# Gates computed as columns, sums and metric of batch 1 on ScalarE, and a reordered last body

### What does this kernel compute?

```python
mod = (_silu(c) @ wmod).reshape(c.shape[0], 6, 1, -1)
sa, ca, ga, sb, cb, gb = (mod[:, k] for k in range(6))
ga = (2 * (ga >= 0) - 1) * jnp.maximum(jnp.abs(ga), 0.25)     # gb the same
h = _layernorm(x) * (1 + ca) + sa
x = x + ga * attention(h)
h = _layernorm(x) * (1 + cb) + sb
x = x + gb * ffn(h)                                           # real(ifft(fft(h) @ w)) + bias

# attention, B, T, D = 2, 2048, 128, 8 heads of 16, window 64
q, v = relu(h @ enc_q), relu(h @ enc_v)
sig = q.mean(axis=1) + q[:, ::8].mean(axis=1) * 0.5
hid = gelu(sig @ w1 + b1)
metric = softplus(base + 0.1 * (hid @ w2 + b2))
dist = sqrt((diff * diff * metric).sum(-1) + 1e-8)            # to the 64 tokens before
infl = exp(-dist of the 32 nearest)
infl = infl / (infl.sum(-1) + 1e-8)
context = infl @ v_of_the_32 + (|q| > 0.2) * 0.1 * (q / |q|) @ (U[h] @ V[h])
out = (q * context) @ decoder
```

### Which lines change?

The gates: before, TensorE made them as rows on all 128 partitions (128x512), and ScalarE and VectorE applied absolute value, floor and sign to them in body 0. After, TensorE makes them as four columns, VectorE applies floor and sign to 128x4 in the head, GpSimd multiplies the identity by each column, and one product with a matrix of ones spreads them to rows, which ScalarE copies. The modulation of the second part also moves to the head. The strided sums of batch 1 and its metric go from VectorE to ScalarE. In the last body, the orders of TensorE, ScalarE, GpSimd and of VectorE's finish change: unit LAST - 2 (its residual, centred product, result) goes up by one group, the half denominator on ScalarE goes ahead of the last group's distance, the epsilon of the half denominator is put in by a TensorE product, and the turned last tokens (XTR) are made one body earlier.

```diff
 # TensorE
-            modulation(1)
             query_product(3)
+            modulation(1)
+            gate_products()      # pG[:, n] = wmod part @ silu_c, 4 columns
             hidden(0)
             metric(0)
             hebbian()
-            gate_rows()          # 128x512 from silu_rows
             pe.wait_ge(q2_ready, 1)
             scores(0)
             scores(1)
+            gate_rows()          # ones @ gate_diagonal, 128x512
             spectrum()
 # GpSimd
+            pool.wait_ge(gate_columns_ready, 1)
+            g.tensor_tensor(gate_diagonal[:], ident..., gate_columns[:]..., ALU.mult).then_inc(gate_diagonal_ready, 1)
 # VectorE, gates
-                dve.wait_ge(gate_abs_ready, 1)
-                v.tensor_scalar(gate_sign[:], bank[3][:, :]..., 0.0, 2.0, ALU.is_ge, ALU.mult)
-                then(v.tensor_scalar(gate_abs[:], gate_abs[:], 0.25, None, ALU.max))
-                v.scalar_tensor_tensor(gates[:], gate_sign[:], -1.0, gate_abs[:], ALU.add, ALU.mult)
+                dve.wait_ge(gate_product, 1)
+                v.tensor_scalar(gate_sign[:], pG, 0.0, 2.0, ALU.is_ge, ALU.mult)
+                then(v.tensor_scalar(gate_floor[:], pG, -1.0, 0.25, ALU.mult, ALU.max))
+                then(v.tensor_tensor(gate_floor[:], pG, gate_floor[:], ALU.max))
+                v.scalar_tensor_tensor(gate_columns[:]..., gate_sign[:], -1.0, gate_floor[:], ALU.add, ALU.mult)
 # VectorE, head
-            for w in range(UNITS):
-                strided(w)
+            strided(0)
             moments1(4)
+            strided(1)
+            moments1(5)
+            strided(2)
+            strided(3)
+            dve.wait_ge(mod_product, 2)
+            dve.wait_ge(gate_product, 1)
+            modulation(1)
+            gate_parts()
             minus_abs(0)
-            moments1(5)
+            moments1(6)
             metric(0)
             dve.wait_ge(metric_ready, 1)
             first_expand()
-            moments1(6)
             moments1(7)
 # VectorE, bodies
-                if i == 4:
-                    metric(1)
-                if i == 0:
-                    gate_parts()
-                    dve.wait_ge(mod_product, 2)
-                    modulation(1)
-                if i == 1:
-                    for w in range(UNITS, 2 * UNITS):
-                        strided(w)
 # ScalarE, new
+            def strided(w):      # called four times in body 1
+                act.wait_ge(q_ready, w + 1)
+                a.activation(strided_q[:]..., unit(Q, w)... [:, :, :, 7], ACT.Copy, accum_out=sums[...])
+            def metric(b):       # body 3, after softplus(1); five small activations
...
 # ScalarE, head
-            act.wait_ge(gate_product, 1)
-            a.activation(gate_abs[:], bank[3][:, :], ACT.Abs).then_inc(gate_abs_ready, 1)
+            act.wait_ge(gate_rows_product, 1)
+            a.activation(gates[:]..., bank[3][:, :], ACT.Copy).then_inc(gates_ready, 1)
 # ScalarE, last body
+                residual_t(LAST - 2)
                 ln_distance(n, 0)
...
-                act.wait_ge(xtr_product, 1)
-                a.activation(XTR..., pXTR, ACT.Copy).then_inc(xtr_copied, 1)      # now in body LAST - 1
                 left_out(n, 0)
                 scores(n + 2, 2)
-                residual_t(LAST - 2)
+                rstd(LAST - 2)
...
                 inverse_norm(LAST - 1)
+                normed_ff(LAST - 2)
                 denominator(LAST - 1)
-                weights_t(n, 0, LAST)
                 left_out(n + 1, 1)
                 scores(n + 3, 3)
-                rstd(LAST - 2)
+                weights_t(n, 0, LAST)
...
-                normed_ff(LAST - 2)
                 weights_t(n + 1, 1, LAST)
+                result(LAST - 2)
                 values(LAST)
                 query_norm(LAST)
                 left_out(n + 2, 2)
-                residual_t(LAST - 1)
+                denominator_half()
                 ln_distance(n + 3, 3)
                 distance(n + 3, 3)
                 decay(n + 3, 3)
+                residual_t(LAST - 1)
                 inverse_norm(LAST)
-                denominator_half()
-                result(LAST - 2)
                 weights_t(n + 2, 2, LAST)
 # GpSimd, last body
                 hebbian(LAST - 1)
-                refined(LAST - 1)
                 weigh(n + 1, 1)
                 distance(n + 2, 2)
+                refined(LAST - 1)
                 scaled(LAST - 1)
                 gated(LAST - 1)
-                gate(LAST)
                 weigh(n + 2, 2)
                 distance(n + 3, 3)
+                refined_half()
+                gate(LAST)
                 hebbian(LAST)
+                gated_half()
                 gate_product_half()
-                refined_half()
-                gated_half()
 # TensorE, last body
+                residual_t(LAST - 2)
+                weights_t(n - 1, 3)
                 scores(n + 2)
-                weights_t(n - 1, 3)
+                centred(LAST - 2)
                 values(LAST)
-                residual_t(LAST - 2)
-                turned_last()
                 scores(n + 3)
                 context(LAST - 1)
-                pe.wait_ge(xtr_copied, 1)
-                centred(LAST - 2)
                 weights_t(n, 0)
                 base(LAST - 2)
+                added(LAST - 2)
                 weights_t(n + 1, 1)
                 norms(LAST)
-                added(LAST - 2)
+                half_context(0)
                 residual_t(LAST - 1)
-                half_context(0)
+                earlier_sum()        # was the first part of earlier_product
                 weights_t(n + 2, 2)
-                earlier_product()
                 last_weights_t()
+                earlier_product()
                 half_context(1)
 # VectorE, finish
-                then(v.tensor_scalar(half_den[:, 1], pDh[1], 1e-8, None, ALU.add))
-                then(v.reciprocal(half_r[:, 1], half_den[:, 1]))
+                then(v.reciprocal(half_r[:, 1], pDh[1]))
...
-                finished(0)
-                finished(1).then_inc(last_out_ready, 1)
                 dve.wait_ge(half_context_ready, 2)
                 then(v.tensor_tensor(half_cr[:, 1], pCh[1], half_rr[:, 1], ALU.mult))
                 dve.wait_ge(qg_ready, 1)
                 v.tensor_tensor(half_o[:, 1], half_cr[:, 1], QG[:], ALU.add).then_inc(half_b_ready, 1)
+                finished(0)
                 residual(2)
                 residual(3)
...
                 moved(2).then_inc(last_stats_ready, 1)
+                finished(1).then_inc(last_out_ready, 1)
```

More of the change, by code:

```diff
@@ L113, in build @@
         silu_c = sb("silu_c", [P, 4, B])
-        silu_rows = sb("silu_rows", [P, B, P])
         mod = sb("mod", [P, 6, B])
         gates = sb("gates", [P, 2, B, D])
-        gate_abs = sb("gate_abs", [P, 2, B, D])
-        gate_sign = sb("gate_sign", [P, 2, B, D])
+        gate_floor = sb("gate_floor", [P, 2, B])
+        gate_sign = sb("gate_sign", [P, 2, B])
+        gate_columns = sb("gate_columns", [P, 2 * B])
+        gate_diagonal = sb("gate_diagonal", [P, 2 * B, D])
+        ones = sb("ones", [P, P])
+        strided_q = sb("strided_q", [P, UNIT // 8])
+        met1 = sb("met1", [P, 3])
         DEC = sb("DEC", [P, B, D])
@@ L174, in build @@
         QG = sb("QG", [P, HALF])
-        half_den = sb("half_den", [P, 2, HALF])
+        half_den = sb("half_den", [P, HALF])
         half_ln = sb("half_ln", [P, HALF])
@@ L215, in build @@
         pQ1 = [bank[6][:, :], bank[7][:, :], bank[6][:, :], bank[7][:, :]] + 4 * [bank[7][:, :]]
-        pmod = [bank[2][:, 0:4].rearrange("p (j b) -> p j b", b=B), bank[2][:, 8:12].rearrange("p (j b) -> p j b", b=B)]
+        pmod = [bank[2][:, 0:4].rearrange("p (j b) -> p j b", b=B), bank[3][:, 8:12].rearrange("p (j b) -> p j b", b=B)]
+        pG = bank[3][:, 0:2 * B].rearrange("p (j b) -> p j b", b=B)
         pF = bank[5][:, 0:D]
@@ L240, in build @@
         padded = sem("padded")
-        rows_ready = sem("rows_ready")
+        gate_columns_ready = sem("gate_columns_ready")
+        gate_diagonal_ready = sem("gate_diagonal_ready")
+        gate_rows_product = sem("gate_rows_product")
         strided_ready = sem("strided_ready")
@@ L251, in build @@
         consts_b_ready = sem("consts_b_ready")
-        gate_abs_ready = sem("gate_abs_ready")
         spectrum_product = sem("spectrum_product")
@@ L409, in _ @@
             g.memset(two[:], 2.0).then_inc(cleared, 1)
+            g.memset(ones[:], 1.0).then_inc(cleared, 1)
             def squares(w):
@@ L581, in refined_half @@
                 pool.wait_ge(half_r_ready, 1)
-                g.tensor_tensor(half_nd[:, 0], half_den[:, 0], half_r[:, 0], ALU.mult).then_inc(half_step, 1)
+                g.tensor_tensor(half_nd[:, 0], half_den[:], half_r[:, 0], ALU.mult).then_inc(half_step, 1)
                 pool.wait_ge(half_step, 1)
@@ L644, in _ @@
             r32 = NH * RANK
[L645 to L648, removed]
```

(113 more changed lines are left out.)

### What does the profiler show before the change?

One profiled execution on the slowest core, in us unless ns is written; L12 is line 12 of the kernel. 1 busy time (PEld: TensorE's weight loads), 2 busy tenths in 40 slices (PEclk: granted clock), 3 DMA queues, 4 the chain that ended last, 5 costly groups with the idle time before them and its releaser, 6 DMA issues.

```text
span 382.1 us, 14663 instructions
## 1 busy us (share of the span) xinstructions
PE 303.3 (79%) x4868; PEld 212.3 (56%) x4868; DVE 365.2 (96%) x3216; ACT 273.0 (71%) x753; POOL 264.6 (69%) x363
## 2 busy tenths in 40 slices
PE   2887688796997969787887879697878878798874
PEld 1465355564664646555555657465555555475653
DVE  5699989999999999999999999999999999999966
ACT  2745776679796877777786867777777869677761
POOL 4267798957685767769495867677694959676752
PEclk9968998899999999999999999999999999999886
DMA  8200000000000000000000000000000000000000
GB/s 283 103 2 3 2 2 4 2 3 1 18 3 15 3 17 3 16 2 16 3 3 16 3 17 3 15 4 14 4 16 2 3 16 3 15 3 17 2 15 29
DMA packets 4539, 6.71 MB, mean 18 GB/s; under 512 B 496, under 2 KB 2928, under 8 KB 4464
## 3 DMA queue, kind: packets, MB, share of 16 engines
q1 hardware_dynamic: 3600, 4.20, 3.3%
q10 hardware_dynamic: 864, 1.59, 1.1%
HBM read 3.68 MB, written 2.10 MB: 15 GB/s over the span
## 4 chain that ended last, share of the span: by engine, by line
DVE 76%; PE 3%; ACT 3%; issue 2%; POOL 1%; DVEq 0%; POOLq 0%; ACTq 0%
DVE R L1136 45%; DVE top L1133 22%; DVE first L1133 7%; PE bank L1445 1%; POOL Y L478 0%; PE bank L1440 0%; ACT Y L765 0%; ACT Y L771 0%; PE bank L1629 0%; PE bank L1589 0%; DVE half_r L1216 0%; PE bank L1418 0%; POOL W L490 0%; PE bank L1617 0%; ACT WT L790 0%
## 5 line engine op out<-in xcount | busy, mean ns | idle before, releaser
L1136 DVE MATCH_REPLACE8 R<-top,R 128x67 f32<-128x67 f32 x764 | 153.3, 211 | 0.0
L1133 DVE MAX8 top<-R 128x8 f32<-128x67 f32 x764 | 116.0, 212 | 0.0
L490 POOL TENSOR_TENSOR W<-Y,U 128x268 f32<-128x268 f32 x63 | 47.6, 755 | 83.2 <-issue 78.0
L1426 PE MATMUL bank<-CO,W 128*128 128x128 f32 x252 | 42.1, 291 | 47.8 <-POOL W L490 47.7
L472 POOL TENSOR_TENSOR A<-Q,HM 128x512 f32<-128x512 f32 x63 | 67.9, 1078 | 2.4 <-DVE MH L1063 1.9
L765 ACT ACTIVATE Y<-Y,eps 128x268 f32<-128x268 f32 x64 | 33.3, 521 | 39.3 <-POOL Y L478 39.1
L777 ACT ACTIVATE U<-R,eps 128x268 f32<-128x268 f32 x63 | 32.8, 521 | 38.0 <-DVE R L1136 37.8
L1426 PEld LDWEIGHTS bank<-CO,W 128*128 128x128 f32 x252 | 26.9, 142 | 57.8 <-POOL W L490 56.1
L1136 DVE MATCH_VALUE_LOAD R<-top,R 128x8 f32 x764 | 58.5, 77 | 0.0
L1136 DVE MATCH_REPLACE8 R<-first,S 128x67 f32<-128x67 f32 x256 | 51.4, 211 | 0.0
L1388 PEld LDWEIGHTS bank<-Q,A 128*32 128x32 f32 x2048 | 40.2, 113 | 13.3 <-issue 1.0
(11 more groups left out here) (196 smaller groups left out, 598.7 us busy)
## 6 DMA issues: line engine op xcount, KB each, us to landing
X<-x SPq DMA_DIRECT2D x8, 256.0 KB, 7.3
out<-OUT SPq DMA_DIRECT2D x14, 128.0 KB, 1.7
WE<-weights ACTq DMA_DIRECT2D x1, 369.5 KB, 6.0
WE<-weights ACTq DMA_DIRECT2D x1, 320.0 KB, 7.9
CO<-consts ACTq DMA_DIRECT2D x1, 320.0 KB, 8.8
CO<-consts ACTq DMA_DIRECT2D x1, 281.5 KB, 6.9
WE<-weights ACTq DMA_DIRECT2D x1, 193.0 KB, 3.9
out<-LOUT SPq DMA_DIRECT2D x1, 128.0 KB, 1.7
```

The source lines that it names most:

```text
L490: g.tensor_tensor(frame, Y[:, u % 2], U[:, u % 2], ALU.mult).then_inc(weights_ready, 1)
L1133: v.max(found[:, k], src[:, u % 2, k]).then_inc(top8_found, 1)
L1136: v.match_replace(R[:, u % 2, k], found[:, k], src[:, u % 2, k], TAKEN).then_inc(marked if r < ROUNDS - 1 else group_taken, 1)
L1426: last = t.transpose(pW[u % 2][:, k], W[:, u * GB + k], ident)
```

### How long did it take before?

| what | value |
|---|---|
| median of 3 runs | 383.78 us |
| profiled execution, its time | 383.94 us |
| profiled execution, its span | 382.1 us |
| VectorE (DVE) busy | 365.2 us, 96% of the span |
| TensorE (PE) busy | 303.3 us, 79% |
| ScalarE (ACT) busy | 273.0 us, 71% |
| GpSimd (POOL) busy | 264.6 us, 69% |
| chain of waits that ended last | DVE 76%, PE 3%, ACT 3% |
| DVE busy in 0 to 26.3 us (head) | 17.90 us |
| DVE busy in 26.3 to 370.0 us | 340.85 of 343.70 us |
| DVE busy in 370.0 to 382.1 us (tail) | 6.41 us |
| mean granted TensorE clock | 0.963 |

### What was predicted before the run?

VectorE was taken to bound the kernel, busy 340.85 of 343.70 us between first selection and tail. The terms summed as 383.8 - 5.0 (middle) + 0.5 (start) - 2.4 (tail) = 376.9 us, range 375.4 to 379.3.

### Did it help?

The edit saved 1.6% of the run time.

The changed kernel takes 378.3 us (median of 4 runs, 377.22 to 378.73) against 384.15 us of the kernel before beside it (383.43 to 384.53): a ratio of 0.984, with an interval of 0.982 to 0.986. That is 5.85 us less, where 6.9 had been forecast; the time lies inside the range given. The profiled execution took 378.4 us, with a span of 376.6 us.

The account below looks back on a forecast made before the run.

Parts of the forecast that it names:

- The gates: Middle of VectorE's work: gates computed as columns ahead of the first scores free 3.22 us between two groups of selection.
- The metric of batch 1: Middle of VectorE's work: its three operations leave VectorE, estimated at 1.0 us from the first one's 0.54 us.
- The four sums of batch 1: Middle of VectorE's work: the strided sums leave VectorE, about 0.8 us, since three of them took 0.61 us.
- The start: Head and first groups: first selection about when it was, then a 0.5 us stall for group 1's scores copied on ScalarE.
- The tail: Last body and finish: 2.4 us gained, from 1.6 at the transposes, 0.3 for a dropped addition, 0.5 for moved finishing operations.
- with that result moved up: Last body: with the ScalarE result earlier, the last transposes wait only for the third group's copy, gaining 1.6 us.
- The strongest way to the other side: First groups and last body: without the 3.2 us catch-up pause, late scores and decays lose 8 us, 385 us; slower 0.02.

### Why the time was inside the range and the tail was not as forecast

The forecast was 376.9 us, from three terms: 5.0 us out of the middle of VectorE's work, 0.5 us back at the start, 2.4 us out of the tail. Measured were 378.3 us against 384.15. The direction and its reason were right. The main cause is that VectorE, busy almost without a gap from the first selection to the last round, lost 6.1 us of other work there: that stretch went from 339.72 to 333.63 us, and with the whole last body and the finish left as they were before, the kernel took 378.58 us, the same as the changed one within the scatter. The middle gave 1.1 us more than forecast and the tail 2.4 us less, and the one error hid part of the other: with the middle as forecast the time would have come out at 379.3, the edge of the range.

**The gates.** They were forecast to free 3.22 us of the middle. The interval from their group of selection to the next fell from 8.42 to 5.24 us, by 3.18. That held. It is read from the two traces; no run puts the gates or the metric back alone.

**The metric of batch 1.** I estimated 1.0 us for three operations of which I had the time of one. The interval fell from 6.23 to 5.23 us. That held. The 0.54 us of the one operation were more than its work: the same operation took 0.13 us in the head, and here it ended at 118.23 us, just after a GpSimd product of 128x512 that ended at 118.22.

**The four sums of batch 1.** This term was mis-sized: 0.8 us were forecast, from the busy time of three of them, and 1.89 us came out, since the interval fell from 7.13 to 5.24 us. The fourth sum had waited 1.10 us for ScalarE's last unit of queries, which the row with the busy time of the first three doesn't show. With the sums alone put back on VectorE the kernel took 380.8 us, 2.5 us more; the wait was then 2.57 us and the interval 8.60 us, because without the gates VectorE reaches the sums sooner. What a part costs depends on what else has been taken away.

**The start.** A stall of 0.5 us in front of group 1 was forecast, and a first selection at the old time. Neither came: group 1 followed in 5.24 us, and the first selection was 0.56 us late. That the sum of the two was right is luck. The 0.56 us are one operation on 128x1 that took 0.73 us beside GpSimd's new 128x512 product: with that product moved behind GpSimd's first expansions the operation took 0.16 us, the selection began 0.51 us earlier and the kernel took 374.16 instead of 374.7 us (measured on a kernel with the best order of the last body found). The Trainium skill, page "SBUF — State Buffer", section "Who interferes with whom", says that a VectorE instruction with two SBUF inputs contends with a GpSimd instruction that reads SBUF, and calls the contention on the ports the two share an exclusive lock. The trace agrees: both inputs of the slow operation are in SBUF, it began at 21.76 us, after GpSimd's product (21.43), and ended at 22.49 us, the product at 22.47.

**The tail.** This is the step that failed. The forecast took 1.6 us from the transposes "with that result moved up" and 0.8 us from the finish (an addition before the reciprocal dropped, two finishing operations moved under waits). From the last round to the end both kernels need 16.1 us. The table splits that time, for one profiled execution each, at VectorE's first weighting after the last decay and at its last reciprocal, in us:

| kernel | last round to weighting | to reciprocal | to end | sum | low clock in this part |
|---|---|---|---|---|---|
| before | 2.37 | 5.64 | 8.1 | 16.1 | 370.8 to 374.2, from 377.6 |
| changed, old last body and finish | 2.37 | 5.26 | 7.6 | 15.3 | from 373.6 |
| changed | 3.68 | 5.17 | 7.3 | 16.1 | 366.4 to 369.8 |
| changed, sums on VectorE again | 2.15 | 5.28 | 7.3 | 14.7 | 368.5 to 371.9 |
| changed, unit put back | 0.97 | 5.33 | 7.3 | 13.6 | 362.8 to 366.2 |
| changed, product put back | 2.10 | 4.44 | 7.3 | 13.8 | 364.7 to 368.1 |
| changed, both put back | 0.96 | 4.03 | 7.3 | 12.3 | from 372.2 |

The transposes did stop waiting for the result on ScalarE (VectorE's wait for them fell from 2.21 to 0.42 us). The finish after the reciprocal is 0.8 us shorter than in the kernel before, but only 0.3 shorter than the same old finish in an execution whose clock fell only behind the last product. Two moves of the change itself ate the gain:

- The unit two from the end, put first in the last body, makes TensorE wait 1.61 us for a result on ScalarE with everything else behind it, and ScalarE then 1.77 us for TensorE. The context of the unit before the last came late, then its denominators, its GpSimd work, the last weights and the last decay, for which VectorE waited 2.70 instead of 1.39 us. With that unit alone put back the wait was gone and the kernel took 375.76 us, 2.5 us less. I had read the move as free because it took one wait away, and hadn't asked what stands behind an instruction that is moved up and has to wait at its new place.
- The product of the unit before the last stands between the last transposes and the last denominators, with the epsilon product behind it, and the reciprocal waits 1.21 us. With the product alone put ahead of the transposes, where TensorE has nothing to do, the reciprocal waited 0.34 us at the same low clock. Added to the kernel with the unit put back, that order took it from 375.76 to 374.7 us; part of this 1.1 us goes with the clock, which was low in that part of the one traced execution and 1.00 in the other.

With both put back, what is left of the reordered last body and finish is worth more than was forecast: the kernel took 374.7 us against 378.58 with the old last body and finish, 3.9 us less. So the gains were there, and the two moves cost about as much (2.5 and 1.1 us).

A third loss stayed in: GpSimd's new order puts a 128x256 product beside the first weighting, which took 0.69 us instead of 0.23, and both inputs of that operation are in SBUF. The last of the four weightings took 0.75 us in the same way, and together they took 2.0 us from the first start to the last end; with the old order only the third was held, at 0.55 us, and the four took 1.4. No run takes this apart.

In the profiled execution of the changed kernel TensorE's granted clock was 0.51, its lower level of 1.2 GHz, from 342.5 to 346.0 us, after three microseconds in which it was busy for 0.70 of 3.00. In the kernel with the unit put back it was busy for 1.87 of 3.00 there and the clock stayed at 1.00. But in the kernel with the product alone put back it was again busy for 0.70 of 3.00 and the clock stayed at 1.00, so the same code meets either level. In that execution, and in the one with the sums on VectorE again, whose clock was also 1.00 in this part, the decay was waited for 1.1 us. So 1.1 us of waiting comes with the moved unit at the full clock, and the other 1.6 us of the 2.7 came in the one execution with the low clock. How often that happens isn't known, since one execution of each kernel has a trace.

The strongest way to the other side, a pile-up of ScalarE, TensorE and GpSimd in the first groups for lack of the gates' pause, did not come: none of the 63 intervals was longer than 5.24 us. In two of the other kernels with the new head the first interval was 5.32 and 5.41 us, which is all that the forecast stall ever came to.

### What carries over to other kernels?

On an engine that is never idle, cost a part by the distance between the two regular instructions around it, not by its busy time: the waits inside it count in full, and here one grew from 1.10 to 2.57 us when the engine got there sooner. Moving an instruction up on an engine with a fixed order also moves its wait up, in front of all that follows; look up when its input is there before calling the move free. Fill a gap of an engine with work whose inputs are there, and keep that work out of the last chain from transposes to denominators.

### What did the runs show of the hardware that was not expected?

A VectorE operation on one element of each partition went from 0.16 to 0.73 us while GpSimd worked on a 128x512 product; both inputs of it were in SBUF. The one beside it with an input from PSUM took 0.16 us while the same product ran (21.57 us). It is not a rare case here: the first operation of the metric took 0.13 us in the head and 0.54 us in the middle of the kernel before, beside this product:

```profile
22.58 0.13 DVE L1060 SCALAR_TENSOR_TENSOR met<-met 128x1 f32<-128x1 f32 x1
```

```profile
117.15 1.07 POOL L472 TENSOR_TENSOR A<-Q,HM 128x512 f32<-128x512 f32 x1
```

The last weightings show it too: 0.69 us beside a GpSimd product and 0.23 without.

The spread of the runs changes with the last body: four runs of the changed kernel span 1.5 us and those of the kernel with the product moved alone 3.1 us, while with the moved unit put back they span 0.5 us. The slower of them had the lower mean clock: the fastest run of the changed kernel (377.22 us) had a mean granted clock of 0.982 and the three others, 378.21 to 378.73 us, 0.977; with the product moved alone 375.76 and 376.2 us had 0.977 and 0.982, and 377.66 and 378.89 us had 0.970 and 0.971. The moved unit alone doesn't make the spread, as the kernel with the sums on VectorE again has it too and its runs span 0.4 us. What decides the level stays open.
